# A gated delta rule on one Trainium2 core: level 32 of the block solve in 32-column stationary tiles, and another order of work in a round

## The chip, the core and the metric

One core of one Trainium2 chip runs the whole program, a decoder layer. The metric is device microseconds from the start to the end of an execution; lower is better. TensorE (PE) multiplies matrices from SBUF into PSUM, VectorE (DVE) and ScalarE (ACT) read PSUM and write SBUF, GpSimd (POOL) works in SBUF alone, SyncE (SP) issues the DMAs. They run side by side and wait for each other on semaphores.

## The reference, cut to what matters

The layer is x + delta rule(norm(x)), then cross attention to a context of 1601 rows, then a gated feed-forward with 2:4 sparsity. The change lies in the delta rule alone. Its batch is 4, its length 256, its width 256; 16 key heads each serve 2 value heads of 128.

```python
qkvz = (hidden_states @ W_qkvz).reshape(Bb, Ss, NUM_K, 2 * DK + 2 * RATIO * DV)
...                      # q, k, v: a causal convolution of 4 taps per channel, then silu
q = _l2norm(q) * DK ** (-0.5)
k = _l2norm(k)
g = -jnp.exp(A_log) * jax.nn.softplus(a + dt_bias)
beta = jax.nn.sigmoid(b)

def step(state, inp):
    qt, kt, vt, gt, bt = inp
    state = state * jnp.exp(gt)[..., None, None]
    pred = jnp.einsum('bhk,bhkv->bhv', kt, state)
    delta = (vt - pred) * bt[..., None]
    state = state + kt[..., None] * delta[..., None, :]
    out = jnp.einsum('bhk,bhkv->bhv', qt, state)
    return (state, out)
...
core = core * jax.lax.rsqrt(var + EPS) * norm_weight * jax.nn.silu(z)
return core.reshape(Bb, Ss, VAL_DIM) @ W_out
```

## The kernel before, in words

The recurrence is worked in chunks of 128 tokens, two per sequence. Within a chunk the deltas solve a unit lower triangular system of 128 x 128, one for each batch, value head and chunk; the second chunk also takes the state that the first one leaves.

The 16 key heads are 16 rounds, n = 0 to 15. Rounds 0 and 1 and the last two are written out; the others are a loop with two rounds in its body (`each_head`, L354). A round has four groups g, which are (chunk, value head): 0 and 1 are the first chunk (`range(HV)`), 2 and 3 the second (`range(HV, NG)`); each holds the four batches side by side. While round n is solved, its projections, convolutions and triangles for round m = n + 1 are made in between ("stage"). The order of the work on each engine is written out by hand in its `body`: TensorE L620, ScalarE L836, VectorE L1042, GpSimd L1203, and SP L416. Each engine does its list in that order and waits where a semaphore is not yet there.

The triangular matrices are inverted by doubling. The 16 x 16 blocks on the diagonal are inverted on GpSimd, one block per lane (`invert`, L1167): SP writes the blocks of `NT` to DRAM, loads them as lanes, GpSimd does 15 elimination steps, SP writes the inverse and loads it into the diagonal blocks of `W` (`lanes`, L387). In SP's list this stands behind `load_wk` (L374), which waits until TensorE has read the weights for the last time, in `gates_z(n, 3)`; the next round's `first_t` (L490) waits for the last load into `W`.

Three levels then join blocks, of 16, 32 and 64 rows: levels 4, 5 and 6 in the code. The change's "level 32" is level 5. `T` holds the transpose of the inverse, so far as it is known, and `W` the inverse itself. A level has these steps: `level_x` (L499) multiplies `NT` by the left halves of `T` into a PSUM bank; `keep_x` (L937) copies that to `X`, times a mask of the sibling blocks; `level_tw` (L528) multiplies `W` by `X`; `update_tw` (L948) subtracts it from `T`. `turn_t` (L515) transposes `T` and ScalarE's `keep_w` puts the odd blocks back into `W` for the next level. At levels 4 and 5 both products take the whole 128 x 128 matrix as the stationary operand, with the mask to throw away what does not belong; at level 6 they take 64 columns of it and need no mask. All of it is fp32, and each fp32 product appears as two pairs of weight load and multiply.

Behind the levels come, for a group, `solve`, `weigh` (VectorE), `outputs`, `keep_o`, `state`, `keep_state`, for the second chunk `from_state` with kT and qT, `right_side`, `keep_qs`, and for both `gate`, `turn`, the norm (`squares`, `rms`) and `project_out` (L587), whose PSUM tile `ob` is read by `add_x` (L1016); the next `project_out` waits for that (`out_free`). `convolve` (L901) is three taps on VectorE over 128 x 1024, for each of the four tiles k, q, v0, v1; the projections for them are `piece` (L433), the token-major copies of v are `v_tokens` and `keep_v`, and the output gates are `gates_z` (L445).

Of the kernel before, what the change touches and what calls it, by code (L numbers as in the profile page):

```python
# [17 lines left out]
P = 128  # L18
# [11 lines left out]
HALF = P // 2  # L30
WCOLS = 2 * P + 2 * HV * P
# [9 lines left out]
C_SUBEYE = C_SIB + (LEVELS - 1 - FIRST_LEVEL) * HALF  # L41
# [3 lines left out]
def shape_constants():  # L45
# [10 lines left out]
    for i, level in enumerate(range(FIRST_LEVEL, LEVELS - 1)):  # L56
        b = 1 << level
        out[:, C_SIB + i * HALF:C_SIB + (i + 1) * HALF] = row // b == 2 * (even // b) + 1
# [169 lines left out]
def phase_delta_rule(nc, sem, x_sb, xnT, consts, G_all, B_all, EG_all, lane_dram, dram):  # L228


    with ExitStack() as ctx:
# [194 lines left out]
        def _(pe):  # L426
# [72 lines left out]
            def level_x(n, par, g, level):  # L499
# [28 lines left out]
            def level_tw(n, g, level):  # L528
# [5 lines left out]
                for b in range(B):  # L534
                    cols = slice(b * HALF, (b + 1) * HALF)
                    if level < LEVELS - 1:
                        last = nc.tensor.matmul(bank[g][:, cols], W[:, g, b, :], X[g][:, b, :], start=True, stop=True)
                    else:
# [81 lines left out]
            def body(n, j, par, stage, stage2):  # L620
                m, mp = n + 1, 1 - par
                mj = j + 1 if par else j
                if not (isinstance(n, int) and n == 0):
                    project_out(n - 1, j, 1 - par, 1, 1)
                if stage:
                    for tile in range(2):
                        for hf in range(2):
                            piece(m, mj, mp, tile, hf)
# [30 lines left out]
                for g in range(NG):  # L659
# [3 lines left out]
                for g in range(HV):  # L663
                    solve(n, par, g)
                if stage:
# [14 lines left out]
                for g in range(HV, NG):  # L680
                    from_state(n, par, g, qT)
                for g in range(HV):
                    turn(n, g)
                for g in range(HV, NG):
                    solve(n, par, g)
                if stage:
                    v_tokens(m, 0, 0)
                project_out(n, j, par, 0, 0)
                for g in range(HV, NG):
                    outputs(n, g)  # L690
                if stage:
                    v_tokens(m, 0, 1)
                project_out(n, j, par, 0, 1)
                if stage:
                    v_tokens(m, 1, 0)
                for g in range(HV, NG):
                    turn(n, g)
                if stage:
# [196 lines left out]
        def _(dve):  # L895
# [5 lines left out]
            def convolve(m, par, tile):  # L901

                kept(m, ("k1", "q1", "v01", "v11")[tile])
                for i, tap in enumerate((2, 1, 0)):
# [32 lines left out]
            def keep_x(n, g, level):  # L937
                dve.wait_ge(g_full[g], n * G_STEPS[g // HV] + X_STEP(level))
                if level < LEVELS - 1:
                    col = C_SIB + (level - FIRST_LEVEL) * HALF  # L940
                    mask = consts[:, col:col + HALF].unsqueeze(1).broadcast_to([P, B, HALF])
# [6 lines left out]
            def update_tw(n, g, level):  # L948
                dve.wait_ge(g_full[g], n * G_STEPS[g // HV] + TW_STEP(level))
                if level < LEVELS - 1:  # L950
# [3 lines left out]
                                            ALU.subtract).then_inc(tw_ready[g], 1)  # L954
                else:
# [86 lines left out]
            def body(n, j, par, stage, stage2):  # L1042
                m, mp = n + 1, 1 - par
                if not (isinstance(n, int) and n == 0):
                    add_x(n - 1, 1, 1)
                if stage:
                    convolve(m, mp, 0)
# [21 lines left out]
                for g in range(NG):  # L1069
                    update_tw(n, g, 6)  # L1070
                for g in range(HV):
                    weigh(n, par, g)
                if stage:
# [5 lines left out]
                for g in range(HV):  # L1079
                    gate(n, par, g)  # L1080
# [1253 lines left out]
```

## Time and profile before

| | us |
|---|---|
| median of 3 runs | 3094.02 (3093.08 to 3094.87) |
| profiled execution, its own time | 3102.2 |
| span of its instructions | 3100.4 |
| TensorE busy, whole span | 2620.7 (85%) |
| VectorE busy | 2274.2 (73%) |
| ScalarE busy | 1903.9 (61%) |
| GpSimd busy | 609.1 (20%) |
| mean granted TensorE clock | 0.942 |

How to read it: the busy shares are means over phases that have different limits. The delta rule takes about the first 1490 us of the span; the diff touches nothing behind it. What an instruction of the delta rule is worth is therefore read in that stretch, round by round, from which wait ends last there. A granted clock of 1.00 is TensorE's upper level (2.4 GHz), 0.50 its lower one (1.2 GHz).

### The profile page before, as it was taken

To read this page: it belongs to the slowest core of one execution; us is meant where nothing else is said; L and a number is where in the kernel's file an instruction comes from. 1 tells how busy PE (TensorE), PEld (TensorE's weight loads), DVE (VectorE), ACT (ScalarE), POOL (GpSimd) and SP (SyncE) were. 2 spreads that over 40 slices of the span, in tenths; PEclk is the share of its full clock that TensorE was granted. 3 is DMA by queue.
4 is the path that set the end of the run, shared out by engine and by line. 5 is a ranking of instruction groups with operands and counts; after the bars stand their busy time and mean duration, and the time that the engine had idled before them with its cause. 6 is when DMAs were issued, how large, how long until landed. Compare 5 with 4: busy or idle time off the path is not lost. (4 is left out here: it accounts for less than half of the span.)

```text
span 3100.4 us, 62019 instructions
## 1 busy us (share of the span) xinstructions
PE 2620.7 (85%) x20526; PEld 1805.6 (58%) x20526; DVE 2274.2 (73%) x4470; ACT 1903.9 (61%) x4303; POOL 609.1 (20%) x937
## 2 busy tenths in 40 slices
PE   4898888999888899898667278998898889899877
PEld 3777777777777788778433234444444444444444
DVE  4566666666666666666455889998898989999856
ACT  3555444554544454553344169998898889899922
POOL 1434432344344333433122000000000000000000
PEclk9999999999999999999899589999999999999989
DMA  2000010000100000010133069999999999999910
GB/s 47 7 21 22 21 22 20 20 8 18 22 21 22 21 18 20 6 26 6 47 84 81 16 120 192 193 197 188 181 202 179 198 181 210 189 196 196 196 48 12
DMA packets 931968, 269.47 MB, mean 87 GB/s; under 512 B 885300, under 2 KB 924984, under 8 KB 930872
## 3 DMA queue, kind: packets, MB, share of 16 engines
q1 hardware_dynamic: 931640, 265.23, 43.1%
q8 instruction: 190, 3.11, 0.4%
q14 instruction: 138, 1.13, 0.1%
HBM read 43.76 MB, written 15.08 MB: 19 GB/s over the span
## 5 line engine op out<-in xcount | busy, mean ns | idle before, releaser
L1940 DVE TENSOR_REDUCE gmax<-a_ps 128x1 f32<-128x512 f32 (+1 forms) x1664 | 1003.6, 661 | 74.0 <-PE a_ps L1837 71.3
L1915 ACT ACTIVATE prob<-e_ps,bias,a_sq 128x1024 int16<-128x1024 f32 (+1 forms) x896 | 982.3, 1098 | 85.8 <-PE e_ps L1847 85.0
L1837 PE MATMUL a_ps<-K,Q 128*128 128x512 bf16 (+1 forms) x1664 | 572.3, 382 | 16.4 <-DMA a_sq<-sq_all 14.0
L1847 PE MATMUL e_ps<-K,Q 128*128 128x512 bf16 (+1 forms) x1664 | 510.0, 383 | 83.2 <-ACT prob L1915 47.9
L907 DVE SCALAR_TENSOR_TENSOR conv<-raw,cw,conv 128x1024 f32<-128x1024 f32 x192 | 316.8, 1651 | 70.5 <-ACT conv L735 66.0
L1847 PEld LDWEIGHTS e_ps<-K,Q 128*128 128x128 bf16 x1664 | 137.2, 99 | 289.4 <-ACT prob L1915 201.4
L1863 PEld LDWEIGHTS o_ps<-V,pT 128*128 128x128 f16 (+1 forms) x6528 | 227.9, 96 | 121.6 <-issue 33.6
L1863 PE MATMUL o_ps<-V,pT 128*128 128x16 bf16 (+1 forms) x6528 | 233.0, 170 | 34.5 <-DMA pT<-prob 33.8
L1837 PEld LDWEIGHTS a_ps<-K,Q 128*128 128x128 bf16 x1664 | 153.5, 98 | 167.9 <-DVE gmax L1940 43.7
L441 PE MATMUL pj<-xnT,wk 128*128 128x512 f32 x512 | 236.0, 604 | 10.9 <-DMA wk<-in_L_attn_W_qkvz 10.7
L734 ACT COPY raw<-pj 128x512 f32<-128x512 f32 x128 | 74.8, 585 | 230.6 <-PE pj L441 230.6
L1023 DVE SCALAR_TENSOR_TENSOR x_sb<-ob,rr,x_sb 128x256 f32<-128x256 f32 x256 | 106.2, 477 | 96.6 <-PE ob L594 64.8
L1915 ACT ACTIVATION_READ_ACCUMULATOR prob<-e_ps,bias,a_sq 128x1 f32 x896 | 168.3, 188 | 0.0
L441 PEld LDWEIGHTS pj<-xnT,wk 128*128 128x128 f32 x512 | 93.8, 193 | 110.8 <-issue 79.9
L594 PE MATMUL ob<-wo,T 128*128 128x256 f32 x256 | 89.0, 509 | 69.2 <-DVE x_sb L1023 69.1
L1191 POOL TENSOR_TENSOR R<-T,last_e 128x512 f32<-128x512 f32 x32 | 47.3, 1499 | 496.9 <-DVE T L962 496.9
L942 DVE TENSOR_TENSOR X<-bank,consts 128x256 f32<-128x256 f32 x128 | 54.3, 424 | 123.2 <-PE bank L508 122.9
L1176 POOL TENSOR_TENSOR lane_t<-lane_w,lane_n 128x15 f32<-128x15 f32 (+7 forms) x240 | 71.7, 299 | 329.0 <-DMA lane_n<-lane_n_dram 311.3
L452 PE MATMUL pj<-wk,xnT 128*128 128x256 f32 x512 | 123.6, 384 | 0.0
L508 PE MATMUL bank<-T,NT 128*128 128x64 f32 x1024 | 123.2, 271 | 0.0
L745 ACT ACTIVATE sz<-pj 128x512 f32<-128x512 f32 x64 | 37.9, 593 | 138.2 <-PE pj L452 138.1
L508 PEld LDWEIGHTS bank<-T,NT 128*128 128x128 f32 x1024 | 121.9, 192 | 0.8
(244 smaller groups left out, 4680.0 us busy)
## 6 DMA issues: line engine op xcount, KB each, us to landing
wk<-in_L_attn_W_qkvz SPq DMA_DIRECT2D x16, 768.0 KB, 4.7
K<-k_parts SPq DMA_DIRECT2D x16, 600.4 KB, 6.8
k_parts<-k3T SPq DMA_DIRECT2D x25, 384.0 KB, 4.2
cx<-in_ctx SPq DMA_DIRECT2D x25, 256.0 KB, 3.8
pT<-prob SPq DMA_TRANSPOSE x384, 3.9
wo<-in_L_attn_W_out SPq DMA_DIRECT2D x16, 256.0 KB, 4.9
lane_n_dram<-NT SPq DMA_DIRECT2D x256, 8.0 KB, 2.0
V<-Vq SPq DMA_DIRECT2D x16, 204.0 KB, 7.3
```

Source lines behind the costliest of these rows:

```text
L441: last = nc.tensor.matmul(ps[:], wk[par][:, k, col:col + P], xnT[:, k, hf * 512:(hf + 1) * 512], start=(k == 0), stop=(k == KD - 1))
L452: last = nc.tensor.matmul(ps[:, b * HV * P:(b + 1) * HV * P], xnT[:, k, toks(c, b0 + b)], wk[par][:, k, 2 * P + HV * P:WCOLS], start=(k == ...
L508: last = nc.tensor.matmul(bank[g][:, cols], NTm[par][:, g, b, :], halves(T[g][:, b, :], 1 << level)[:, :, 0, :], start=True, stop=True)
L594: last = nc.tensor.matmul(ob[b // 2][:, b % 2, :], YT[c * HV + h][:, b, :], wo[par][:, h, :], start=True, stop=True)
L734: nc.scalar.copy(raw[tile % 2][:, 2 * hf:2 * hf + 2, TAPS - 1:], ps)
L907: nc.vector.scalar_tensor_tensor(conv[tile][:], raw[tile % 2][:, :, tap:tap + S], cw[par][:, tile, tap:tap + 1], conv[tile][:], ALU.mult, ...
L1023: last = nc.vector.scalar_tensor_tensor(rows, ob[b // 2][:, b % 2, :], rr[g][:, b:b + 1], rows, ALU.mult, ALU.add)
L1837: nc.tensor.matmul(a_ps[(i % UNITS + k) % ARING][:, 0:ga(k).stop - ga(k).start], Q[hp][:, t * P:(t + 1) * P], K[hp][:, ga(k)], start=True, ...
L1847: last = nc.tensor.matmul(e_ps[(i + k) % 2][:, s - lo:e - lo], Q[hp][:, t * P:(t + 1) * P], K[hp][:, s:e], start=True, stop=True)
L1863: last = nc.tensor.matmul(o_ps[:, 0:HD], pT[parity(i)][0:keys, c, :].bitcast(F16), V[hp][0:keys, c, :], start=(c == 0), stop=(c == CH - 1))
L1915: nc.scalar.activation(prob[parity(i)][:, ge(k)], e_ps[(i + k) % 2][:, 0:ge(k).stop - ge(k).start], ACT.Exp, bias=bias[parity(i)][:, 0:1], ...
L1940: nc.vector.tensor_reduce(gmax[parity(i)][:, k:k + 1], a_ps[(i % UNITS + k) % ARING][:, 0:ga(k).stop - ga(k).start], AX_X, ALU.max).then_i ...
```

## The change

Three things, all in the delta rule.

1. At level 5 both products take only the columns that are wanted. For each batch and each of the two pairs of 32-row blocks (`QUARTERS`), `level_x` multiplies the 32 columns `odd` of `NT` (stationary) by the 32 columns `left` of `T` into the PSUM rows `odd`; `level_tw` does the same with `W` and `X`. `X` has 32 columns for each batch instead of 64, needs no mask (it is multiplied by -1), and `update_tw` copies two pieces of 32 rows into `T` instead of subtracting 64 columns of all rows. Level 4 stays as it was, and its mask is the only one left.
2. The first chunk is solved ahead of the second chunk's last level: `solve` of groups 0 and 1 stands before `level_tw(6)` of groups 2 and 3. Behind `from_state` with qT, `solve` of groups 2 and 3 comes before `turn` of 0 and 1, and the out projections each move one place later; on VectorE `gate` and `rms` of the first chunk move later and `add_x` with them. The first two `piece` of the next round come ahead of the last `project_out` of this one.
3. `convolve` can do single taps. The taps of the tiles v0 and v1 are spread between `update_tw(6)` and `rms`, one at a time; of tile k two come ahead of the last `add_x` and one behind it.

```diff
 level_x, level 5 (level_tw alike, with W and X):
-                    if level < LEVELS - 1:
+                    if level == FIRST_LEVEL:
                         last = nc.tensor.matmul(bank[g][:, cols], NTm[par][:, g, b, :],
                                                 halves(T[g][:, b, :], 1 << level)[:, :, 0, :], start=True, stop=True)
+                    elif level < LEVELS - 1:
+                        for left, odd in QUARTERS:
+                            last = nc.tensor.matmul(bank[g][odd, b * QUARTER:(b + 1) * QUARTER], NTm[par][:, g, b, odd],
+                                                    T[g][:, b, left], start=True, stop=True)
...
 keep_x:
+                elif level < LEVELS - 1:
+                    nc.vector.tensor_scalar(X[g][:, :, 0:QUARTER], bank[g][:, 0:P].rearrange("p (b t) -> p b t", b=B),
+                                            -1.0, None, ALU.mult).then_inc(x_ready[g], 1)
...
 update_tw:
+                elif level < LEVELS - 1:
+                    for left, odd in QUARTERS:
+                        last = nc.vector.tensor_copy(T[g][odd, :, left], bank[g][odd, 0:P].rearrange("p (b t) -> p b t", b=B))
+                    last.then_inc(tw_ready[g], 1)
...
 TensorE body:
+                if stage:
+                    piece(m, mj, mp, 0, 0)
+                    piece(m, mj, mp, 0, 1)
                 if not (isinstance(n, int) and n == 0):
                     project_out(n - 1, j, 1 - par, 1, 1)
...
-                for g in range(NG):
+                for g in range(HV):
                     level_tw(n, g, 6)
                 if stage:
                     piece(m, mj, mp, 3, 0)
                 for g in range(HV):
                     solve(n, par, g)
+                for g in range(HV, NG):
+                    level_tw(n, g, 6)
...
                 for g in range(HV, NG):
                     from_state(n, par, g, qT)
+                for g in range(HV, NG):
+                    solve(n, par, g)
                 for g in range(HV):
                     turn(n, g)
-                for g in range(HV, NG):
-                    solve(n, par, g)
                 if stage:
                     v_tokens(m, 0, 0)
-                project_out(n, j, par, 0, 0)
                 for g in range(HV, NG):
                     outputs(n, g)
+                project_out(n, j, par, 0, 0)
...
 VectorE body:
+                if stage:
+                    convolve(m, mp, 0, range(0, 2))
                 if not (isinstance(n, int) and n == 0):
                     add_x(n - 1, 1, 1)
                 if stage:
-                    convolve(m, mp, 0)
+                    convolve(m, mp, 0, range(2, 3))
...
+                if stage:
+                    convolve(m, mp, 2, range(0, 1))
                 for g in range(HV):
                     weigh(n, par, g)
-                if stage:
-                    convolve(m, mp, 2)
+                for g in range(HV, NG):
+                    update_tw(n, g, 6)
+                if stage:
+                    convolve(m, mp, 2, range(1, 2))
                 for g in range(HV):
                     keep_o(n, par, g)
+                if stage:
+                    convolve(m, mp, 2, range(2, 3))
                 for g in range(HV):
                     keep_state(n, g)
```

## Rows read from the trace of the kernel before

**Rows 1.** Stretches: us; busy PE, PEld, DVE, ACT, POOL (instructions); clock, DMA share, GB/s.
```profile
819.30:876.00 56.70, 54.98 (x434) 48.62 (x433) 34.23 (x64) 30.13 (x76) 10.89 (x12) 1.00 0.00 1
876.00:908.00 32.00, 25.62 (x130) 19.39 (x129) 21.52 (x42) 14.59 (x49) 16.36 (x41) 0.89 0.23 50
889.60:893.30 3.70, 3.70 (x9) 2.88 (x10) 3.02 (x5) 2.56 (x16) 3.04 (x9) 0.50 0.00 0
...
171.30:177.00 5.70, 5.66 (x18) 4.83 (x19) 4.90 (x10) 2.69 (x17) 4.68 (x14) 0.50 0.00 0
```
**Rows 2.** Timeline of PE: start, us, operation [idle before, releaser].
```profile
190.26 1.91 PE L496 MATMUL bank<-consts,W 128*128 128x128 f32 x16
...
868.82 2.02 PE L548 MATMUL bank<-R,Kt 128*128 128x128 f32 x16 [1.72 <-DVE E L980]
...
889.60 3.78 PE L594 MATMUL ob<-wo,T 128*128 128x256 f32 x8 [4.63 <-DVE x_sb L1023]
...
901.09 7.07 PE L441 MATMUL pj<-xnT,wk 128*128 128x512 f32 x16
908.00 1.91 PE L496 MATMUL bank<-consts,W 128*128 128x128 f32 x16
...
1351.70 1.91 PE L496 MATMUL bank<-consts,W 128*128 128x128 f32 x16
```
**Rows 3.** Timeline of SP's DMA issues, three rounds.
```profile
158.01 0.40 SPq L379 DMA_DIRECT2D wk<-in_L_attn_W_qkvz  x1
...
876.17 0.40 SPq L379 DMA_DIRECT2D wk<-in_L_attn_W_qkvz  x1
...
900.65 0.34 SPq L401 DMA_DIRECT2D lane_w_dram<-lane_w  x1
902.35 3.75 SPq L408 DMA_DIRECT2D W<-lane_w_dram  x8
...
1319.92 0.40 SPq L379 DMA_DIRECT2D wk<-in_L_attn_W_qkvz  x1
```
**Rows 4.** DMA issues from 870 to 912: count, KB each, median us to landing.
```profile
W<-lane_w_dram SPq DMA_DIRECT2D x8, 16.0 KB, 1.9
```
**Rows 5.** Timeline of PE, levels 5 and 6 of one round.
```profile
925.10 1.00 PE L508 MATMUL bank<-T,NT 128*128 128x64 f32 x8
925.94 0.61 PE L525 MATMUL ob<-consts,T 128*128 128x128 f32 x4
926.38 1.00 PE L508 MATMUL bank<-T,NT 128*128 128x64 f32 x8
...
933.67 3.68 PE L537 MATMUL bank<-X,W 128*128 128x64 f32 x32
937.18 1.95 PE L452 MATMUL pj<-wk,xnT 128*128 128x256 f32 x8
...
939.50 0.68 PE L511 MATMUL bank<-T,NT 128*64 128x64 f32 x8
...
940.69 0.68 PE L511 MATMUL bank<-T,NT 128*64 128x64 f32 x8
...
945.62 2.08 PE L539 MATMUL bank<-W,X 128*64 128x64 f32 x32
947.62 1.98 PE L441 MATMUL pj<-xnT,wk 128*128 128x512 f32 x4
```
**Rows 6.** Timeline of PE in the attention phase, the shortest pairs of the trace.
```profile
2301.38 0.71 PE L1863 MATMUL o_ps<-V,pT 128*128 128x16 bf16 x19
```
**Rows 7.** Timeline of DVE, three taps alone and three beside GpSimd's products.
```profile
881.23 3.92 DVE L907 SCALAR_TENSOR_TENSOR conv<-raw,cw,conv 128x1024 f32<-128x1024 f32 x3
...
915.53 6.37 DVE L907 SCALAR_TENSOR_TENSOR conv<-raw,cw,conv 128x1024 f32<-128x1024 f32 x3
```
**Rows 8.** Timeline of PE, the last back: its start and its end.
```profile
1408.28 1.95 PE L548 MATMUL bank<-S,qT 128*128 128x128 f32 x16
...
1433.50 1.91 PE L496 MATMUL bank<-consts,W 128*128 128x128 f32 x16
```

More of the change, by code:

```diff
@@ L30 @@
 HALF = P // 2
+QUARTER = P // 4
+QUARTERS = ((slice(0, QUARTER), slice(QUARTER, HALF)), (slice(HALF, HALF + QUARTER), slice(HALF + QUARTER, P)))
 WCOLS = 2 * P + 2 * HV * P
@@ L40 @@
 C_SIB = 3 * P
-C_SUBEYE = C_SIB + (LEVELS - 1 - FIRST_LEVEL) * HALF
+C_SUBEYE = C_SIB + HALF
 C_COLS = C_SUBEYE + SUB * SUB
@@ L55, in shape_constants @@
     even = np.arange(HALF)[None, :]
-    for i, level in enumerate(range(FIRST_LEVEL, LEVELS - 1)):
-        b = 1 << level
-        out[:, C_SIB + i * HALF:C_SIB + (i + 1) * HALF] = row // b == 2 * (even // b) + 1
+    out[:, C_SIB:C_SIB + HALF] = row // SUB == 2 * (even // SUB) + 1
     return out
@@ L535, in level_tw @@
                     cols = slice(b * HALF, (b + 1) * HALF)
-                    if level < LEVELS - 1:
+                    if level == FIRST_LEVEL:
                         last = nc.tensor.matmul(bank[g][:, cols], W[:, g, b, :], X[g][:, b, :], start=True, stop=True)
+                    elif level < LEVELS - 1:
+                        for left, odd in QUARTERS:
+                            last = nc.tensor.matmul(bank[g][odd, b * QUARTER:(b + 1) * QUARTER], W[:, g, b, odd],
+                                                    X[g][:, b, 0:QUARTER], start=True, stop=True)
                     else:
@@ L625, in body @@
                 if stage:
-                    for tile in range(2):
-                        for hf in range(2):
-                            piece(m, mj, mp, tile, hf)
+                    piece(m, mj, mp, 1, 0)
+                    piece(m, mj, mp, 1, 1)
                 for g in range(NG):
@@ L695, in body @@
                     v_tokens(m, 1, 0)
-                for g in range(HV, NG):
-                    turn(n, g)
-                if stage:
                     v_tokens(m, 1, 1)
@@ L899, in kept, with convolve @@
                 dve.wait_ge(pj_free[b], count)
-            def convolve(m, par, tile):
-                kept(m, ("k1", "q1", "v01", "v11")[tile])
-                for i, tap in enumerate((2, 1, 0)):
+            def convolve(m, par, tile, steps=range(TAPS - 1)):
+                if steps[0] == 0:
+                    kept(m, ("k1", "q1", "v01", "v11")[tile])
+                for i in steps:
+                    tap = TAPS - 2 - i
                     if i:
@@ L949, in update_tw @@
                 dve.wait_ge(g_full[g], n * G_STEPS[g // HV] + TW_STEP(level))
-                if level < LEVELS - 1:
+                if level == FIRST_LEVEL:
                     b = 1 << level
@@ L954, in update_tw @@
                                             ALU.subtract).then_inc(tw_ready[g], 1)
+                elif level < LEVELS - 1:
+                    for left, odd in QUARTERS:
+                        last = nc.vector.tensor_copy(T[g][odd, :, left], bank[g][odd, 0:P].rearrange("p (b t) -> p b t", b=B))
+                    last.then_inc(tw_ready[g], 1)
                 else:
@@ L1083, in body @@
                 if stage:
+                    convolve(m, mp, 3, range(1, 2))
                     q_numbers(m, mp)
@@ L1087, in body @@
                 for g in range(HV):
-                    rms(n, par, g)
+                    gate(n, par, g)
+                if stage:
+                    convolve(m, mp, 3, range(2, 3))
                 for g in range(HV, NG):
                     weigh(n, par, g)
+                for g in range(HV):
+                    rms(n, par, g)
                 if stage:
-                    convolve(m, mp, 3)
                     keep_v(m, mp, 0, 0)
-                add_x(n, 0, 0)
                 for g in range(HV, NG):
@@ L1098, in body @@
                     gate(n, par, g)
+                add_x(n, 0, 0)
                 if stage:
                     keep_v(m, mp, 0, 1)
+                for g in range(HV, NG):
+                    rms(n, par, g)
                 add_x(n, 0, 1)
@@ L1103, in body @@
                     keep_v(m, mp, 1, 0)
-                for g in range(HV, NG):
-                    rms(n, par, g)
-                if stage:
                     keep_v(m, mp, 1, 1)
```

12 lines of the change are left out of this document (6 added, 6 removed).

## The prediction, made before the changed kernel was timed

> **What bounds the kernel now.** I read the cores view first (one core, nothing to compare), then the page's slices, and then only the stretch from 90 to 1490 us, where the delta rule runs 16 rounds, one for each key head; the later phases are untouched by the diff. Two rows by stretch cut a round into two parts. The front runs from the transposes of `first_t` to the end of the last gate product `gates_z(n, 3)`: 56.7 us, TensorE busy for 55.0 of them, all at the full clock. The back runs from there to the next `first_t`: 32.0 us with TensorE busy for only 25.6, and a mean granted clock of 0.89 [rows 1]. So the front is bound by TensorE, and an instruction saved there is time saved. Its one stall is 1.72 us ahead of `state`, which waits for VectorE's `keep_o` (E); VectorE has three convolution taps in one piece ahead of that copy. It stands in 15 rounds [rows 2].
>
> The back has two chains that end almost together. One is TensorE's: the out projection waits 4.63 us for `add_x`, runs behind that idle time at half the clock (8 of them in 3.78 us, at 0.50 [rows 1, 2]), and at last come the 6.9 us of `piece`, at the end of which `first_t` starts at 908.00 [rows 2]. The other is SP's. SP waits for the end of `gates_z(n, 3)` to reload the weights, and the blocks of the inversion are queued behind that: out to DRAM, back as lanes, 15 steps on GpSimd, out again, back into W. SP leaves its wait at 876.17, has the inverse at 900.65 and issues the eight W loads from 902.35 to 906.10 [rows 3]; the last starts about 905.6 and lands 1.9 us later [rows 4], so about 907.5, half a us ahead of `first_t` and 31.4 after SP's release. Over the 14 rounds that have this chain, `first_t` comes 32.25 us (first) to 31.78 (last) after SP's release, 32.5 in the mean [rows 2, 3]; the chain alone has a mean of 31.1 over the 14. What the reader is to see: the back can hardly become shorter than now, whatever the new order saves TensorE there.
>
> **The change part by part.** The profiled execution took 3102.2 us (span 3100.4); the median of the runs shown is 3094.0, 0.26% less. I take the differences from the profile and put them on the median.
>
> *Level 32 (level 5 in the code).* Before, each group's four X products take 8 weight-load-and-multiply pairs, because fp32 takes two passes: 0.84 us, then four transposes 0.44, so 1.28 for each of four groups; the T update takes 32 pairs from 933.67 to 937.18, 3.51 us or 110 ns a pair [rows 5]. After, each product becomes two of 32 stationary columns and 32 moving ones, so twice the pairs. No row shows such a pair. The row of 64 stationary columns (level 6) runs 32 pairs from 945.62 to 947.62, 62.5 ns [rows 5]; a line through 128 and 64 columns gives 39 ns at 32. One end is the shortest pair in the trace, 19 in 0.71 us or 37 ns [rows 6]; the other is that narrower tiles gain nothing over 62.5. I take 39, nearest to the line and to the 37. Level 6 also shows what changing shape costs: its cycle of 8 pairs and a turn is 1.19 us [rows 5], where 0.50 + 0.44 would be 0.94, so 0.25 for going in and out. X and turn: 4 x (16 x 0.039 + 0.44 + 0.25) = 5.26 against 5.13, +0.13. Update: 64 x 0.039 + 0.12 = 2.62 against 3.51, -0.89. Together -0.76 a round, times 16: -12.2 us.
>
> The Trainium skill, TensorEngine Tiling (Array Packing), Key Properties, says that a change of the tiling mode drains the engine. The level-6 cycle agrees, with its 0.25 us; without this term the sum would be 16 us lower.
>
> On VectorE the X copy shrinks to half the elements and the T update becomes two copies of a quarter each. Both fit under TensorE's 0.62 us a group; the products `piece` and `gates_z` behind each step cover the last of them. I cost them at nothing; uncovered, they would be some 0.2 us a round.
>
> *First chunk solved ahead, taps singly.* With `solve` of groups 0 and 1 ahead of the second half of `level_tw(6)`, and one tap ahead of `weigh`, one ahead of `keep_o`, one behind it, the order on the two engines becomes: solve ends, `weigh`, two W copies, tap (1.3 us alone, 3.92 for three [rows 7]), `keep_o` about 0.9 us before TensorE is through `outputs` and the two q transposes. So the stall goes: 15 x 1.72 = -25.8. Late next in the front is nothing, by my estimate from the same durations: `keep_state` starts 0.3 us behind its product, and the QK products, 1.8 us of TensorE, stand between it and its reader. Splitting `level_tw(6)` in two goes in and out of the narrow shape once more: 16 x 0.25 = +4.0.
>
> *Back.* The new order has no long wait for `add_x`: gates and out projections follow one another with waits of 0.1 to 1.1 us, about 2.7 us in all (two for the second chunk's `keep_qs` and `weigh`, two for `add_x`). TensorE's work is 25.6 less what the half clock costs (2.35, below), 23.3; so it is ready for `first_t` after 26 us. SP's chain is untouched but for one thing: the first two taps of the next q/k convolution now run against the last 2 us of the inversion on GpSimd. Three taps take 3.92 us alone and 6.37 beside GpSimd's products [rows 7], so each slows the other; I put 0.45 us on the chain (from -0.8, since two gate products that overlap the inversion now come before it, to +2). Back after: 31.1 + 0.45 = 31.6 against 32.5: 14 x -0.9 = -12.6.
>
> *What that idle time costs.* TensorE now waits 31.6 - 26 = 5.6 us in one piece, directly ahead of `first_t`. Before, every wait of some 4.6 us ahead of the out projection was followed by half clock (14 of 14 rounds; the front, with its wait of 1.72 us, has none). It lasted at least 3.70 us and in the first round 5.70 us, all busy at 0.50 [rows 1]; half of that is lost, 1.85 to 2.85, and I take 2.35. Before, this fell into the back; now it falls on `first_t` and `gates_z(0)`, in the part that TensorE bounds: 14 x 2.35 = +32.9. This is the step that eats most of the gain.
>
> *Ends.* The last back has no chain on z3 and no `piece` behind it: 25.2 us from 1408.28 to 1433.50 [rows 8], after 23.3 - 6.9 + 2.7 = 19, -6.2. The last round has no taps; there `add_x(0,0)` comes behind the gates: about +1.
>
> Sum: -12.2 - 25.8 + 4.0 - 12.6 + 32.9 - 6.2 + 1.0 = -18.9. 3094.0 - 18.9 = 3075.1; I say 3075.
>
> **The rivals.**
> *1. No half clock behind the new wait.* If the idle time is shorter or broken up (the return of TensorE's loop, a late evacuation by ScalarE), the 32.9 us fall away: 3042. For it: waits of 1.7 us cost nothing, and alternate rounds have the loop's return in the back. Against it: 5.6 us is longer than the 4.63 that always cost the clock.
> *2. Narrow pairs have a floor (slower).* If a pair of 32 columns costs the 62.5 ns of the 64-column row, X and turn are 4 x (1.00 + 0.69) = 6.76 (+1.63) and the update 4.12 (+0.61): +2.2 a round instead of -0.76, so 48 us more: 3123, slower than before. It decides from 18.9/16/128 = 9 ns over 39, so from 48 ns a pair. For it: twice the instructions, and two column groups that alternate, which no row has. Against it: 37 ns a pair in [rows 6].
> The Trainium skill, TensorE: Matmul & The Clock Gate, Part 1, says that with hardware decode off the sequencer spends about 62 ns on each MATMUL; by it the time would be this rival's. The 37 ns of [rows 6] speak against it here.
> *3. The chain of SP grows, or the stall stays.* With the full +2 us of contention in each of 14 backs it is 3075 + 14 x 1.55 = 3097; the same time, within 4 us, comes out if `keep_o` is as late as now (+25.8). For it: taps and GpSimd's work slow each other to 1.6 times. Against: only 2 us overlap, and `keep_o` has 0.9 us to spare.
>
> **How the numbers follow.** Forecast 0.48, with its own range of 3060 to 3092 (37 ns a pair -4, clock loss 1.85 or 2.85 -7 or +7, contention); rival 1 0.22; rival 2 0.13; rival 3 0.13; anything else 0.04. The range of 3034 to 3104 holds the forecast, rival 1 with 8 us below its time (the lower pair price and the lower clock loss are in it), and rival 3; it leaves out rival 2 and some of the rest. A measurement here can tell about 0.2%, 6 us, from no change. Faster, below 3088: 0.43 of the forecast and all of rival 1: 0.65. Same: 0.05 of the forecast and most of rival 3: 0.15. Slower: rival 2, a part of rival 3 and the rest: 0.20.
>
> **What would show it.** Level 32: L508's and L537's narrow form near 39 ns a pair and the cycle with the turn near 1.3 us. Stall: no idle time ahead of `state`. Back: SP's release to `first_t` near 31.6 us, with a TensorE wait of about 5 us ahead of `first_t` that ends on the W load. Clock: 0.50 in the first 4 to 5 us of the front, none at the first out projection. I am wrong if `first_t` still starts at the end of `piece`, if the pairs take over 48 ns, or if the half clock is gone from both places.

## The result, and the profile after

| | before | after |
|---|---|---|
| median | 3093.55 us (3073.43 to 3094.87, 4 runs) | 3010.33 us (3008.43 to 3012.02, 4 runs) |
| profiled execution | 3102.2 us, span 3100.4 | 3012.02 us, span 3010.2 |
| end of the delta-rule phase in the profile (the last `add_x`) | 1492.4 us | 1414.9 us |
| the rest of the span | 1608.0 us | 1595.3 us |

The changed kernel takes 0.9746 of the time before, 95% interval 0.9705 to 0.9786, so it is 2.5% faster. The forecast had the direction, but 3010 lies below its range, which ended at 3034. The change touches only the delta-rule phase, and that ends 77.6 us earlier; the forecast was 18.9. The phases behind it are the same code in both and differ by 12.6 us between these two profiles (they took 1590.7 to 1601.3 us in the profiles of the experiments), so below I compare kernels by the end of the delta-rule phase.

One round after, by stretches. The columns are: us; busy PE, PEld, DVE, ACT, POOL (instructions); granted clock, DMA share, GB/s. The first line is the beginning of the front that starts at 862.24, the second the beginning of the one that starts at 780.13; then the whole front from 780.13, and the back that follows it.
```profile
862.24:866.24 4.00, 4.00 (x20) 3.92 (x21) 0.00 (x0) 2.28 (x4) 3.84 (x4) 0.62 0.00 0
780.13:784.13 4.00, 4.00 (x29) 3.79 (x30) 0.56 (x1) 3.29 (x5) 3.92 (x4) 1.00 0.02 4
780.13:832.13 52.00, 51.83 (x498) 44.33 (x499) 32.54 (x66) 28.96 (x74) 17.92 (x17) 1.00 0.01 2
832.13:862.24 30.11, 23.64 (x129) 17.67 (x128) 22.84 (x45) 15.54 (x51) 15.45 (x40) 0.99 0.24 53
```
The front is 52.0 us where it was 56.7 [rows 1], and the back 30.1 where it was 32.0. TensorE is busy for 51.83 of the 52.00: its one stall of before [rows 2] is gone. The clock was at 0.89 in the back and at 1.00 in the front; now it is at 0.99 in the back, and the first 4 us of some fronts run at 0.62.

Timeline of PE in the changed kernel: start, us, operation [idle before, releaser].
```profile
715.68 0.45 PE L512 MATMUL bank<-T,NT 128*32 128x32 f32 x16
716.05 0.65 PE L529 MATMUL ob<-consts,T 128*128 128x128 f32 x4
716.64 0.45 PE L512 MATMUL bank<-T,NT 128*32 128x32 f32 x16
...
723.20 1.21 PE L544 MATMUL bank<-X,W 128*32 128x32 f32 x64
724.34 1.99 PE L452 MATMUL pj<-wk,xnT 128*128 128x256 f32 x8
...
732.82 1.15 PE L547 MATMUL bank<-W,X 128*64 128x64 f32 x16
733.89 1.98 PE L441 MATMUL pj<-xnT,wk 128*128 128x512 f32 x4
...
742.27 1.04 PE L462 MATMUL pj<-consts,qT 128*128 128x128 f32 x8
743.14 1.95 PE L556 MATMUL bank<-R,Kt 128*128 128x128 f32 x16
...
769.35 3.69 PE L441 MATMUL pj<-xnT,wk 128*128 128x512 f32 x8 [1.81 <-issue]
...
780.13 1.97 PE L496 MATMUL bank<-consts,W 128*128 128x128 f32 x16 [1.93 <-DMA W<-lane_w_dram]
...
862.24 3.45 PE L496 MATMUL bank<-consts,W 128*128 128x128 f32 x16 [4.40 <-DMA W<-lane_w_dram]
```
Level 5: the T update has 64 pairs and takes 724.34 - 723.20 = 1.14 us, 17.8 ns a pair; it had 32 pairs in 3.51 us [rows 5]. The cycle of X and turn is 716.64 - 715.68 = 0.96 us, where it was 1.28; the four of this round take 3.99 us. `state` at 743.14 starts without a wait. `first_t` waits for its W load, 4.40 us in one round and then 3.45 us at work, 1.93 in another and then 1.97 at work.

SP's DMA issues in the back that begins at 832.13: start, us, operation.
```profile
832.13 0.40 SPq L379 DMA_DIRECT2D wk<-in_L_attn_W_qkvz  x1
...
841.77 0.34 SPq L398 DMA_DIRECT2D lane_n<-lane_n_dram  x1
855.36 0.34 SPq L401 DMA_DIRECT2D lane_w_dram<-lane_w  x1
857.09 3.75 SPq L408 DMA_DIRECT2D W<-lane_w_dram  x8
```
From the load of the lanes to the inverse being written are 13.59 us here, 13.1 to 13.6 in 11 of the 14 rounds with this chain and 14.7 to 15.1 in the other three; before, mostly 13.8 to 14.1.

PE's waits of the phase (90 to 1420 us): what waited, for what; us in all, times, longest.
```profile
PE bank L496 <- DMA W<-lane_w_dram: 59.0, 14, 7.2
PE ob L602 <- DVE x_sb L1043: 29.6, 34, 1.8
PE pj L441 <- issue: 9.9, 5, 2.2
PE bank L556 <- DVE E L1034: 6.3, 15, 0.8
```
The first line is the new wait ahead of `first_t`. The second is what is left of the long wait for `add_x`: none is over 1.8 us. The last is not the old stall: it stands ahead of the second chunk's `solve` in the back, 0.4 us in most rounds.

### The profile page after: what moved, and what is told of

Same layout as the page of the kernel before. It is cut to its first block and busy times, and to the rows that moved or that the text cites. A ratio compares the mean times of both kernels' runs of the same rounds, so it can differ in the third digit from the quotient of the medians.

```text
span 3010.2 us, 64131 instructions
## 1 busy us (share of the span) xinstructions
PE 2552.8 (85%) x21550; PEld 1721.4 (57%) x21550; DVE 2217.8 (74%) x4534; ACT 1904.7 (63%) x4303; POOL 564.1 (19%) x937
## 3 DMA queue, kind: packets, MB, share of 16 engines
q14 instruction: 139, 1.14, 0.1%
## 5 line engine op out<-in xcount | busy, mean ns | idle before, releaser
L1878 PE MATMUL e_ps<-K,Q 128*128 128x512 bf16 (+1 forms) x1664 | 506.1, 380 | 77.6 <-ACT prob L1946 46.7
L920 DVE SCALAR_TENSOR_TENSOR conv<-raw,cw,conv 128x1024 f32<-128x1024 f32 x192 | 274.8, 1432 | 81.0 <-ACT conv L746 79.0
L452 PE MATMUL pj<-wk,xnT 128*128 128x256 f32 x512 | 131.5, 402 | 0.0
L954 DVE TENSOR_TENSOR X<-bank,consts 128x256 f32<-128x256 f32 x64 | 27.1, 424 | 140.7 <-PE bank L508 140.7
L1222 POOL TENSOR_TENSOR R<-T,last_e 128x512 f32<-128x512 f32 x32 | 32.6, 1039 | 462.9 <-DVE T L982 462.9
L452 PEld LDWEIGHTS pj<-wk,xnT 128*128 128x128 f32 x512 | 98.2, 202 | 13.7
L1523 PE MATMUL kv_ps<-wkv,cxT 128*128 128x512 f32 (+1 forms) x204 | 104.0, 656 | 0.3 <-ACT cxT L1574 0.2
L496 PE MATMUL bank<-consts,W 128*128 128x128 f32 x256 | 47.2, 361 | 59.0 <-DMA W<-lane_w_dram 59.0
```

Source lines behind the costliest of these rows:

```text
L452: last = nc.tensor.matmul(ps[:, b * HV * P:(b + 1) * HV * P], xnT[:, k, toks(c, b0 + b)], wk[par][:, k, 2 * P + HV * P:WCOLS], start=(k == ...
L920: nc.vector.scalar_tensor_tensor(conv[tile][:], raw[tile % 2][:, :, tap:tap + S], cw[par][:, tile, tap:tap + 1], conv[tile][:], ALU.mult, ...
L1523: last = nc.tensor.matmul(kv_ps[c][0:rows, :], cxT[c][:, kk, 0:rows], wkv[:, kk, :], start=(kk == 0), stop=(kk == KD - 1))
L1878: last = nc.tensor.matmul(e_ps[(i + k) % 2][:, s - lo:e - lo], Q[hp][:, t * P:(t + 1) * P], K[hp][:, s:e], start=True, stop=True)
```

## The experiments

The first question is why a pair of level 5 costs 18 ns where the forecast had 39. *Theory A:* pairs in different columns of the array overlap, and the code puts them in turn (the left half of the output rows, then the right); a pair by itself costs the 36 to 39 ns of the line. *Theory B:* a pair of 32 columns costs 18 ns by itself, and the line through 128 and 64 columns was wrong. The second question is what the new order is worth, and what holds the back. In this section a front ends at the start of the product behind `gates_z(n, 3)`, some 0.2 us ahead of the ends above: so taken, the shortest fronts of the changed kernel are 51.8 us, and the kernel before has 56.65, with backs of 32.7 in the mean.

**No alternation.** The changed kernel with the two halves of level 5 after each other instead of in turn, in both products:
```diff
-for b in range(B):
-    for left, odd in QUARTERS:
+for left, odd in QUARTERS:
+    for b in range(B):
```


> The changed kernel with one edit: at level 5 the two products take all four batches of the first 32-row block pair and then all four of the second, where the changed kernel goes from one pair to the other with every product. Same instructions, same operands, another order; so TensorE changes its column group once in a group of products where it did so with each. In the changed kernel the T update takes 64 pairs in 1.14 us, 18 ns a pair. Theory A (two column groups overlap, so alternation halves the price of a pair): about 36 to 39 ns a pair, the update 2.3 to 2.5 us, X 0.6 us a group, the front 2.0 to 2.3 us longer in each of 16 rounds, so 32 to 37 us more than the changed kernel: 3043 to 3048. Theory B (a 32-column pair costs 18 ns by itself): no difference, 3010.

3014.39 us (3007.78 to 3022.37), 0.9769 of before (0.9733 to 0.9804); the phase ends at 1415.3. Groups by line in this kernel (count | busy us, mean ns | idle), then two lines of its timeline:
```profile
L508 PE MATMUL bank<-T,NT 128*32 128x32 f32 x1024 | 37.9, 199 | 0.0
L548 PE MATMUL bank<-X,W 128*32 128x32 f32 x1024 | 24.2, 199 | 0.0
...
708.54 0.59 PE L508 MATMUL bank<-T,NT 128*32 128x32 f32 x16
...
716.41 1.51 PE L548 MATMUL bank<-X,W 128*32 128x32 f32 x64
```
The same groups of the changed kernel:
```profile
L512 PE MATMUL bank<-T,NT 128*32 128x32 f32 x1024 | 28.5, 199 | 0.0
L544 PE MATMUL bank<-X,W 128*32 128x32 f32 x1024 | 19.3, 197 | 0.0
```
The order alone makes the T update 1.25 times as long (24.2 for 19.3 us) and X 1.33 times. So pairs of different halves overlap, but the mean of a pair in this order, to the start of the next group, is 22.5 ns, not 36. The starts of single multiplies in the trace tell why. In the changed kernel they come 7 and 25 ns apart in turn, so two start in every 32 ns. Here, at either end of a group, they come 31 or 32 ns apart (the very first step is 53); in between many come 5 or 6 ns after another, so runs of eight overlap with their neighbours. A pair by itself thus takes 32 ns, two go side by side, and Theory A holds with 32 in the place of 36 to 39. The shortest fronts are 52.4 to 52.5 us for 51.8, where Theory A expected 2 us more; in the time of the whole run the change of order can't be told from none.

**Level 5 alone**: the kernel before with only the two halves of level 5 taken from the change (`level_x`, `level_tw` and the copies that serve them); order of work and taps as before.

> The kernel before with level 5 of the change alone: the order of the work is that of before. If level 5 is worth what the changed trace shows (X and turns 3.99 for 5.13 us, update 1.14 for 3.51, so 3.5 us a round), the front is 53.3 us, the back stays at 32.5, the wait ahead of state stays at 1.7: 16 x 3.5 = 56 us less than before, 3038. If the faster level only moves the wait (VectorE's two copies, or a longer stall ahead of state), less than 30 us are left: above 3063.

3034.84 us (3031.95 to 3039.38), 0.9827 (0.9793 to 0.9862). The phase ends at 1435.9, 56.6 us before that of the kernel before, where the measured -3.5 us a round ask for 56. The fronts are 53.3 to 53.4 us (56.65 before), so 3.3 shorter: 0.17 us a round go to a wait of the transposes for ScalarE's copy into W, the third line. The phase's first `first_t` came 1.8 us earlier, which is no gain of level 5. The backs are 32.5 in the mean (32.7 before), and both old waits are there:
```profile
PE bank L558 <- DVE E L997: 25.8, 15, 1.7
PE ob L604 <- DVE x_sb L1040: 96.7, 30, 4.6
PE ob L531 <- ACT W L769: 2.6, 15, 0.2
```

**Order alone**: the changed kernel with level 5 as it was before (one tile of 128 columns, the mask for X, one copy each).

> The changed kernel with level 5 of before: the new order of the work alone. By the terms of the prediction (stall -25.8, split +4, back -12.6, half clock ahead of first_t +32.9, ends -5) 6.5 us less than before: 3087. By the terms as the changed trace shows them (back 30.6 for 32.5, half clock in about every second round, 1.4 us a round in the mean) about 26 us less: 3068. Front without half clock 55.5 us.

3073.26 us (3055.96 to 3075.58), 0.9938 (0.9916 to 0.996). The phase ends at 1479.1, 13.4 us earlier than before. The prediction's own terms without level 5 add up to -6.7, so the sum of this part was nearly right, but in part by luck: the half clock costs 21 us here where 32.9 were forecast, the 14 backs give 8.5 where 12.6 were, and the last back 2.2 where 6.2 were. Fronts are 55.0 to 55.1 us, and 56.7 to 58.05 where `first_t` had waited over 5 us:
```profile
PE bank L498 <- DMA W<-lane_w_dram: 75.2, 15, 9.3
```
The two halves give 56.6 + 13.4 = 70.0 us; together they give 77.6. In every second round of the loop the inversion here takes mostly 15.0 to 15.1 us, for 13.6 in the changed kernel, and six backs are 2.2 to 2.9 us longer than there, 15.7 in all, more than the 7.6 that the sum lacks; the work in the wait, below, shows what the inversion's last steps meet.

**Lanes ahead**: the changed kernel, with SP's blocks of the inversion (and the load of wo) queued ahead of the weight reload that waits for `gates_z(n, 3)`.
```diff
 def body(n, j, par, stage, stage2):
-    if stage2:
-        load_wk(n + 2, par, True)
     if stage:
         ...
         lanes(n + 1, 1 - par)
+    if stage2:
+        load_wk(n + 2, par, True)
```


> The changed kernel with one edit in SP's list: the blocks of the inversion (lanes) come ahead of the reload of the weights, so that they no longer wait for the end of the last gate product. If the back is bound by SP's chain (30.6 us from SP's release to first_t, with waits of 1.6 to 7 us of TensorE for the W load at its end), the chain now ends long before TensorE is through and the back falls to TensorE's own 26 to 27 us; the half clock behind that wait (front 53.4 in the mean for 52.0) goes too: 14 x (4 + 1.4) = 76 us less than the changed kernel, 2934. If instead TensorE's return through its loop, or its own work, binds the back, no more than 15 us: 2995 or above. If the weights, now loaded later, come too late for piece, a wait on the weight load shows up there.

2973.87 us (2971.39 to 2980.58), 0.9631 (0.9596 to 0.9667); the phase ends at 1378.4, 36.5 us before the changed kernel's. All fronts take 51.7 to 51.8 us, the backs 28.3 to 32.7. SP in this kernel, `first_t` of the next round, PE's waits, and two groups of VectorE with what GpSimd did beside them:
```profile
695.84 14.53 SPq L395 DMA_DIRECT2D lane_n_dram<-NT  x16
...
733.24 3.76 SPq L408 DMA_DIRECT2D W<-lane_w_dram  x8
737.04 0.45 SPq L379 DMA_DIRECT2D wk<-in_L_attn_W_qkvz  x1
```
```profile
836.51 1.91 PE L496 MATMUL bank<-consts,W 128*128 128x128 f32 x16
```
```profile
PE ob L602 <- DVE x_sb L1043: 43.0, 34, 1.9
```
```profile
733.32 2.51 DVE L1008 TENSOR_TENSOR AT<-E,sz 128x512 f32<-128x512 f32 x2
...
739.11 1.22 DVE L1017 SCALAR_TENSOR_TENSOR rr<-ss,eq 128x4 f32<-128x4 f32 x1
```
```profile
732.80 4.93 POOL L1158 TENSOR_TENSOR gm<-consts,gk 128x512 f32<-128x512 f32 x4
...
739.04 1.27 POOL L1175 TENSOR_TENSOR AT<-AT,QK 128x512 f32<-128x512 f32 x1
```
The W loads are now issued ahead of the weight reload, no wait for them is left in rounds 1 to 15, and no front runs at half clock. So SP's chain did hold the back of the changed kernel. The gain is still only half of what I expected: the back is now TensorE's and VectorE's own, the waits for `add_x` have grown (43.0 us for 29.6), and VectorE's operations are slower where GpSimd's products, which follow the inversion and so come earlier too, now lie beside them (the two `AT` products 2.51 us for 1.28, the `rr` of four columns 1.22 for 0.13 to 0.15).

*Theory C*, after the first four: a pair occupies the columns of its own stationary tile for a time that grows with the larger of stationary and moving columns, and pairs in other columns that follow it overlap with it. *Theory D:* the price goes with the size of the tile alone, whatever the order.

**64 stationary columns**: the changed kernel, with level 5 in two tiles of 64 stationary columns, still in turn (the second half of each tile computes rows that nobody reads).
```diff
-for left, odd in QUARTERS:
-    ...matmul(bank[g][odd, ...], NTm[par][:, g, b, odd], T[g][:, b, left], ...)
+for i, (left, odd) in enumerate(QUARTERS):
+    pair = slice(i * HALF, (i + 1) * HALF)
+    ...matmul(bank[g][pair, ...], NTm[par][:, g, b, pair], T[g][:, b, left], ...)
```


> The changed kernel with level 5 in tiles of 64 stationary columns (both blocks of a pair) and 32 moving ones; the 32 rows too many are computed and not used. As many instructions as in the changed kernel. It tells what sets the price of a pair. If the stationary columns do (the weight load): 62 ns a pair as at level 6, the T update 4.0 us for 1.14, X 1.0 us a group, the front 5 us longer than the changed kernel's 51.8. If the 32 moving columns do: 18 to 23 ns as now, the update 1.2 to 1.5 us, the front 51.8 to 53.

3031.27 us (one run); the phase ends at 1433.2. A line of the timeline:
```profile
809.51 2.06 PE L546 MATMUL bank<-X,W 128*64 128x32 f32 x64
```
To the start of the next group, at 811.50, that is 31.1 ns a pair, half of the 62.5 of the row of 64 columns [rows 5], whose pairs all lie in one half. None of my expectations was 31: two halves in turn give twice the rate. The single starts come 7 and 52 ns apart in turn, so each half starts a pair every 58 to 59 ns, though only 32 columns move.

**Level 4 in tiles**: lanes ahead, and also level 4 in four tiles of 32 columns (64 moving) instead of one of 128.
```diff
-last = ...matmul(bank[g][:, cols], W[:, g, b, :], X[g][:, b, :], ...)
+for q in range(4):
+    rows = slice(q * QUARTER, (q + 1) * QUARTER)
+    last = ...matmul(bank[g][rows, cols], W[:, g, b, rows], X[g][:, b, :], ...)
```
(and so for X).

> SP's order of the run with the lanes ahead, and level 4 in four tiles of 32 stationary columns with all 64 moving ones: 128 pairs for each of its two steps, where 32 pairs of 128 columns take 3.51 us. If the stationary columns set the price, and neighbouring tiles overlap: 18 to 23 ns a pair, a step 2.3 to 2.9 us, the front 1.2 to 2.4 us shorter than 51.75, 20 to 38 us less than the 2974 of the run with the lanes ahead: 2936 to 2954. If the 64 moving columns set it: 55 to 62 ns, a step 7 to 8 us, the front 7 to 9 us longer, 3090 to 3110.

2944.17 us (2939.73 to 2951.04), 0.9518 (0.9482 to 0.9553), the fastest kernel of those with four runs or more; the phase ends at 1341.7, most fronts are 49.6 us. Four times the pairs:
```profile
L510 PE MATMUL bank<-T,NT 128*32 128x64 f32 x2048 | 31.9, 220 | 0.0
L545 PE MATMUL bank<-X,W 128*32 128x64 f32 x2048 | 33.7, 220 | 1.1 <-issue 1.1
```
31.9 us for 2048 pairs is 15.6 ns each.

**Level 4 in two tiles of 64**, otherwise as the last:

> As the run with level 4 in tiles, but with two tiles of 64 stationary columns and 64 moving ones, the two halves of the array in turn. Level 6 has the same shape in one half of the array only, at 62.5 ns a pair. Theory C (a pair occupies its own column group for about max(stationary, moving) columns, and groups that take turns overlap): 31 ns a pair, 64 pairs a step in 2.0 us, the front as with four tiles, 49.6. Theory D (loads and multiplies follow each other whatever the group, and narrow shapes are only cheaper): 62 ns, a step 4.0 us, the front 52.7 or more.

2937.96 us (one run), fronts 49.6, the phase ends at 1341.1. Its timeline:
```profile
902.75 2.08 PE L545 MATMUL bank<-X,W 128*64 128x64 f32 x64
904.76 2.05 PE L486 MATMUL pj<-consts,gm 128*128 128x128 f32 x16
```
2.01 us for 64 pairs is 31.4 ns. The instructions have the size of level 6's 62.5 ns [rows 5]; the two halves in turn halve it. The single starts are 7 and 52 ns apart here too, so each half again starts a pair every 58 to 59 ns, as level 6 does in its one half. Theory C holds; by size alone it would have stayed at 62.5.

**Level 4, one column group after the other**: as level 4 in tiles, with the loop over `q` outside of that over `b`.
```diff
-for b in range(B):
-    for q in range(4):
+for q in range(4):
+    for b in range(B):
```


> As the run with level 4 in tiles (four of 32 stationary and 64 moving columns, 16 ns a pair), but all four batches of one column group come before the next group. Theory C without any look ahead: 62 ns a pair, 128 pairs in 8 us, the front 61 us. Theory C with the overlap at the seams only that the run without alternation showed (23 ns where 18 became 36 by C): some 30 to 45 ns, a step 4 to 6 us, the front 53 to 57. Theory D: as with alternation, 16 to 18 ns, the front 49.6.

2999.82 us (one run), fronts 53.7, the phase ends at 1406.0:
```profile
L509 PE MATMUL bank<-T,NT 128*32 128x64 f32 x2048 | 70.9, 222 | 0.0
L552 PE MATMUL bank<-X,W 128*32 128x64 f32 x2048 | 70.9, 222 | 0.0
```
The same instructions on the same data, in another order, take 70.9 us instead of 31.9; to the start of the next group that is 34 ns a pair, for 16 with the groups in turn. At either end of a group, where no other column group's pairs lie beside them, the single starts are 56 ns apart. That is the clearest row of the case: not the size of the tile, but what follows it, makes the 16 ns.

**Taps in one**: the changed kernel, with the three taps in one piece again, ahead of `keep_o`.

> The changed kernel with the three taps of tile v0 in one piece again, ahead of the first chunk's keep_o, behind the second chunk's W copies. It tells whether the single taps or the earlier solve take the wait ahead of state away. By the durations of the trace three taps (3.9 to 4.7 us) then end about 2 us behind outputs, so: a wait of 1.5 to 2.5 us ahead of state in each of 15 rounds, the front 53.5 to 54 us without half clock, 25 to 35 us more than the changed kernel. If the earlier solve alone gives the room: no wait, front 51.8.

3030.22 us (one run); the phase ends at 1427.1, 12.2 us later. The shortest fronts are 52.8 us for 51.8. The wait ahead of `state` is back in 15 rounds, but shorter:
```profile
PE bank L556 <- DVE E L1000: 11.8, 15, 0.8
```
So of the 25.8 us of this wait [rows 2] the single taps take away 11.8, less than I expected, and the earlier solve the other 14.0. Two fronts of this kernel, behind waits of 2.50 and 1.89 us ahead of `first_t`, ran at half clock for a while as well (54.5 us; granted clock 0.59 and 0.68 in their first 4 us), where the changed kernel has none after waits so short.

**Work in the wait**: the changed kernel, with 32 transposes of the identity ahead of `first_t` in rounds 1 to 14 (their result is overwritten), so that TensorE doesn't idle for so long.

> The changed kernel with 32 transposes of the identity into a bank that is free (3.5 us of TensorE at the full clock), ahead of first_t in rounds 1 to 14, where TensorE waits for the W load. Their result is overwritten. If the longer fronts (53.3 to 54.7 us in 9 of 14 rounds) are the half clock behind that wait: all fronts 51.8, about 21 us less there; the back stays at 30 where the wait was 4 us and more, and grows by 1 to 2 us in the 5 rounds where it was below 2; in all 10 to 15 us less in the delta rule. If the longer fronts come of something else, they stay.

3017.51 us (one run); the phase ends at 1423.4, 8.5 us later instead of 10 to 15 earlier: a miss. Yet the clock does what was expected: after remaining waits of 1.2 us or less, or none, a front takes 51.7 to 51.8 us; after waits of 3.4 us or more, 53.4 to 54.6. The loss is in the backs, 30.4 to 34.5 us. GpSimd, VectorE, SP and PE in this kernel:
```profile
510.44 1.34 POOL L1218 TENSOR_TENSOR lane_w<-lane_w,lane_t 128x39 f32<-128x39 f32 x1
```
```profile
510.38 2.61 DVE L924 SCALAR_TENSOR_TENSOR conv<-raw,cw,conv 128x1024 f32<-128x1024 f32 x2 [2.98 <-ACT conv L750]
```
```profile
489.60 8.53 SPq L395 DMA_DIRECT2D lane_n_dram<-NT  x16
```
```profile
521.52 2.89 PE L496 MATMUL bank<-consts,W 128*128 128x128 f32 x16 [3.74 <-DMA W<-lane_w_dram]
```
SP in the same round of the changed kernel:
```profile
498.98 7.51 SPq L395 DMA_DIRECT2D lane_n_dram<-NT  x16
```
Where taps run beside the inversion, one of its GpSimd steps takes 1.34 us, for 0.26 to 0.27 in the changed kernel. The taps are no earlier than there: in this round they begin 21.8 us after SP's release in both kernels. The inversion is later: SP takes 8.53 us to issue the blocks of `NT` (one of the 16 issues 1.43 us, the others 0.4), the first GpSimd step begins 12.85 us after the release instead of 11.78, and so two of its last steps fall beside the taps, which in the changed kernel all but the last step miss. This is so in every second round of the loop, and their backs are 1.8 to 2.9 us longer. Why SP's issue takes longer there stays open. In the rounds between, the added work itself holds `first_t` up by 1.4 to 3.4 us, where I expected 1 to 2.

## Why the prediction was right or wrong, step by step

The 77.6 us have exact parts, read from the starts of `first_t` and the ends of `gates_z(n, 3)`: the first `first_t` starts 1.9 us later, the 15 fronts ahead of the last round are 50.2 us shorter in all (56.8 to 53.5 each), the 14 backs 25.7 (32.5 to 30.7 each), the last back 2.1, the last round 1.4.

| term | forecast | measured |
|---|---|---|
| level 5 | -12.2 | -56 (3.51 less 1.14, and 5.13 less 3.99: -3.5 a round) |
| stall ahead of `state` | -25.8 | -25.8 |
| `level_tw(6)` split | +4.0 | +2.2 (1.07 us twice for 2.00) |
| 14 backs | -12.6 | -26 |
| half clock ahead of `first_t`, rounds 1 to 14 | +32.9 | +20.6 (what these fronts have over 52.0) |
| last back | -6.2 | -2.1 |
| last round | +1.0 | +1.9 (1.4 shorter, where level 5 and the split give 3.4) |
| not foreseen | 0 | +7.7 (the late start 1.9, half clock in round 0 1.6, and 0.28 a front by which 52.0 is over the 51.72 of these terms; 0.17 of that is the wait for ScalarE's copy into W) |

**The step that failed is the price of a narrow pair, 39 ns.** It was taken from a line through two rows [rows 5], 110 ns at 128 stationary columns and 62.5 at 64. In both rows all pairs go to the same columns of the array, one after the other. The change's pairs go to two column groups in turn, product by product, and there they cost 17.8, because pairs of the two groups run side by side: the line's price was near that of one pair by itself, 32 ns by the single starts, and the sum counted the pairs one after the other. The prediction had seen this ("two column groups that alternate, which no row has") and put it down to the rival that makes the kernel slower. And the lower bound of 37 ns [rows 6] was again a row of pairs that all use the same columns (128 stationary ones), so it was no bound. The runs fill the table (fp32, full clock, moving columns 64 unless said, ns a pair):

| stationary tile | same columns again | column groups in turn |
|---|---|---|
| 128 | 110 [rows 5] | none |
| 64 | 62.5 [rows 5]; single starts 58 apart | 31.4 (two groups); 31.1 with 32 moving |
| 32 | 34, in runs of eight pairs; single starts 56 apart where nothing overlaps | 16 (four groups) |
| 32, with 32 moving | 22.5, in runs of eight pairs; single starts 32 apart where nothing overlaps | 17.8 (two groups) |

Two groups in turn halve the price of 64 columns. Four groups of 32 bring it to 16, no lower than about half of the two groups' 31.4, so no more than the same work per time. The means of the runs of eight lie below the price of a pair by itself, since neighbouring runs overlap; no kernel here had longer runs.

The Trainium skill, TensorEngine Tiling (Array Packing), Key Properties, says that different tiles can load weights and multiply in parallel. The runs agree (34 against 16 ns), and the prediction should have made a rival of that sentence; it weighed only the one beside it, on the drain. The Trainium skill, TensorE: Matmul & The Clock Gate, Part 1, with its 62 ns for a MATMUL with hardware decode off, would have given rival 2; the runs show 15.6 ns for a weight load and a multiply together, so that price is not paid here.

**The 0.25 us for changing shape** held at level 5: the cycle of 16 pairs and a turn is 0.96 to 1.20 us (the longest with the wait of 0.17 for ScalarE), where 16 x 17.8 ns + 0.44 us would be 0.72. One more change at level 6 cost only 0.14.

**The stall** went as described, and nothing took its place in the front (51.83 us busy of 52.00). The experiment with the taps in one piece shows that the earlier solve and the single taps each do about half of it (14.0 and 11.8 of the 25.8 us).

**The back** was read rightly as SP's chain: with the lanes queued ahead, the wait for W is gone. Its change had the wrong sign of contention: I added 0.45 us for taps beside the inversion; the inversion became shorter instead in 11 of 14 rounds (13.1 to 13.6 us for 13.8 to 14.1), and rounds with outliers (34.4, 35.6 us before; there the loads into W had landed 2.2 and 4.1 us earlier, so TensorE was last) went. The lower end of my bound, -0.8 us, was the nearer one. Two GpSimd steps of the inversion that lay beside VectorE's gate products (`AT`) are the difference; one of them before, and the same step after:
```profile
620.35 0.62 POOL L1183 TENSOR_TENSOR lane_w<-lane_w,lane_t 128x55 f32<-128x55 f32 x1
```
```profile
597.86 0.29 POOL L1214 TENSOR_TENSOR lane_w<-lane_w,lane_t 128x55 f32<-128x55 f32 x1
```
That the taps beside the inversion cost so little is partly luck: in three rounds, and in every second one of the kernels with the order alone and with work in the wait, two steps fell beside taps at 1.1 to 1.3 us each, and the inversion was some 2 us longer, the upper end of my bound.

**Half clock.** The mechanism was right: the loss moved from the out projection to `first_t`. Its size was 20 us, not 32.9, since I took all 14 rounds alike. In alternate rounds the return of TensorE's loop stands ahead of `piece` (the "issue" line, 1.81 us), which splits the idle time; then at most 2.02 us are left ahead of `first_t`, and the front runs at full clock. Waits of 4.4 us or more were always followed by a longer front. That the split alone decides is not shown: with the taps in one piece the waits are split too, and two of those five fronts had half clock. So rival 1 was true in five rounds of 14, and for the first of the reasons it gave, the loop's return.

**The rest.** Rivals 2 and 3 did not come: no pair over 48 ns, and the chain shrank in the mean. The last back was 4 us longer than forecast: its waits, for `add_x` above all, add up to 5.8 us, where I took 2.7 over from the other backs. Had the pair price been 17.8, the same sum would have come to -18.9 - 43.8 = -62.7, some 3031.

## What to carry to other kernels

A price read from rows in which all instructions use the same part of an engine says nothing of instructions that use different parts in turn; ask of every bound which parts its row uses. Narrow stationary tiles of TensorE pay when neighbours in the order of issue lie in different column groups, so put the loop over column groups innermost. Where an engine's wait is taken away, look at the length of the idle time that is left in one piece, and at who is queued behind the transfer that ends it: here one move in SP's queue gave another 36 us.

## What the runs showed of the hardware

- In fp32, pairs of weight load and multiply in one column group start 32 ns apart with 32 stationary and 32 moving columns, 56 with 32 and 64, 58 to 59 with 64 stationary and 32 or 64 moving. Pairs of other column groups start 5 to 7 ns after them and run beside them, so with the groups in turn a pair comes every 16 to 18 ns at 32 stationary columns; level 4's pairs took 34 ns for 16 with one group after the other (the order of two loops exchanged).
- A tile of 64 stationary columns costs the same per work as one of 32 in turn: 64 pairs in 2.01 us, 128 in about 2.0.
- A small operation of VectorE or GpSimd that lay beside a large one of the other was slowed far more than large ones: a GpSimd step on 39 columns took 1.34 us for 0.26 beside a tap of 1.28, a VectorE operation on 4 columns 1.22 for 0.13 to 0.15 beside a GpSimd product of 1.27, and each ended within 0.2 us of the other engine's operation. Three taps took 6.37 for 3.92 beside GpSimd's products [rows 7].
- In the changed kernel, fronts at half clock followed waits of 2.76 us (round 0) and of 4.4 to 7.25 us on TensorE's side, those at full clock waits of 2.02 us or less. With the taps in one piece, half clock also followed waits of 1.89 and 2.50 us, so the length of the last wait does not tell it alone.
